# Attention kernel: opening re-ordered, outputs turned by VectorE, keys projected in four chunks

## The diff under test

Opening: GpSimd makes one small base pattern (`quad_base`), and VectorE zeroes `selectors` and copies the base in. The second rounded copy of the queries comes from VectorE rather than ScalarE. Value projections and reads of batch 0 are woven between the key splits and selections. The sum of the queries is taken in two halves, and it and the maximum stand at other places. Spreads: one DMA for each slot instead of four. Outputs: the products are written with gaps, so that each 25 queries start a block of 32 columns; VectorE turns that bank by 32x32 blocks, scales, masks and adds the residual in that layout, and residual and store move as four DMAs for each batch. `finish_outputs` no longer uses the shared bank. Keys: four pieces of 361 columns.

```diff
+    KPARTS = 4
+    KCOLS = SK // KPARTS
+    SPANS = 4
+    SPAN = SQ // SPANS
...
             def replicate(parity, source, slots):
-                for t in range(QUADS):
-                    for s in slots:
-                        sp.dma_start(k_parts[s:P:SLOTS, parity, t, 0:SK].bitcast(F32),
-                                     source[t:P:QUADS, :].bitcast(F32)).then_inc(k_replicated, 16)
+                for s in slots:
+                    sp.dma_start(k_parts[s:P:SLOTS, parity, :, 0:SK].bitcast(F32),
+                                 source[:].bitcast(F32)).then_inc(k_replicated, 16)
...
+            def by_spans(ap, b, c):
+                return row(ap, b).rearrange("(g r) (h c e) -> c r h g e", r=SPAN, h=HALVES, e=PAIR * DH)[c]
...
-            def store(b):
+            def store(b, parity):
                 sp.wait_ge(out_ready, b + 1)
-                sp.dma_start(row(out, b), x_rows(b)).then_inc(out_stored, 16)
+                for c in range(HALF_PAIRS):
+                    at = c * VCOLS
+                    sp.dma_start(by_spans(out, b, c), residual[at:at + SPAN, parity]).then_inc(out_stored, 16)
...
-            selected = selectors[:].bitcast(F32)
-            nc.gpsimd.memset(selected, 0.0).then_inc(selecting, 1)
-            pool.wait_ge(selecting, 1)
-            for kind, copies in (...):
-                nc.gpsimd.memset(selected[:, :, kind, :, copies], 1.0).then_inc(selecting, 1)
-            pool.wait_ge(selecting, 5)
-            for t in range(QUADS):
-                nc.gpsimd.affine_select(out=selectors[:, t], in_=selected[:, t], ...)
+            nc.gpsimd.memset(quad_base[:], 1.0).then_inc(base_step, 1)
+            pool.wait_ge(base_step, 1)
+            nc.gpsimd.affine_select(out=quad_base[:], in_=quad_base[:], compare_op=ALU.is_equal, fill=0.0, base=0,
+                                    pattern=[[-1, QUADS], [-QUADS, 32]], channel_multiplier=1).then_inc(base_step, 1)
...
-            OUTPUTS = (-1, 0)
-            KEYS = tuple((c, AFTER) for c in range(KCHUNKS))
-            VALUES = tuple((KCHUNKS + g, NEXT) for g in range(VGROUPS))
-            SIDE_WORK = tuple((step,) for step in VALUES + KEYS + (OUTPUTS,))
-            FIRST_SIDE_WORK = (((0, NEXT), (1, NEXT)), ((2, NEXT),), *((step,) for step in VALUES), KEYS[0:2], KEYS[2:])
+            KEYS = tuple((c, AFTER) for c in range(KPARTS))
+            VALUES = tuple((KPARTS + g, NEXT) for g in range(VGROUPS))
+            SIDE_WORK = tuple((step,) for step in VALUES + KEYS)
+            FIRST_SIDE_WORK = (((0, NEXT),), ((1, NEXT), (2, NEXT)), ((3, NEXT), VALUES[0]), VALUES[1:2], VALUES[2:3],
+                               (VALUES[3], KEYS[0]), KEYS[1:3], KEYS[3:4])
...
-                        o_ps[c * VCOLS:(c + 1) * VCOLS, half * PCOLS:(half + 1) * PCOLS],
+                        o_spans[c * VCOLS:(c + 1) * VCOLS, half, :, :, 0:SPAN],
...
-            def copy_outputs(b):
+            def turn_outputs(b):
                 dve.wait_ge(pv_done, UNITS * (b + 1))
-                v.tensor_copy(o_sb[:], o_ps[:, 0:HALVES * PCOLS]).then_inc(o_copied, 1)
+                v.transpose(turned[:].rearrange("p h j g w -> p (h j g w)"), o_ps).then_inc(o_copied, 1)
...
             def split_keys(b, parity, used):
                 max_keys(b, parity, used)
+                if not isinstance(b, int) or b > 1:
+                    turn_outputs(b - 2)
...
             def batch(b, parity, last=False, keys=True):
                 used = works_before(b)
-                copy_outputs(b - 1)
...
-                finish_keys(b + 1)
                 for g in range(VGROUPS):
                     finish_values(b + 1, 1 - parity, g, used + g)
-                    if g == 0:
-                        spread_queries(b + 1, 1 - parity)
+                    if g < 2:
+                        finish_keys(b + 1, g)
+                    elif g == 2:
+                        finish_outputs(b - 1, 1 - parity)
+                spread_queries(b + 1, 1 - parity)
...
             def first_batch():
-                for c in range(KCHUNKS):
+                read_keys(1, 0, 0)
+                max_queries()
+                for c in range(1, KPARTS):
                     read_keys(1, c, c)
...
+                for g in range(VGROUPS):
+                    finish_values(1, 1, g, used + g)
+                    if g in (0, 1):
+                        sum_queries(g)
+                    elif g == 2:
+                        mask_queries()
...
-                max_queries()
                 bound_scores(0, 0)
                 bound_scores(1, 1)
-                mask_queries()
+                sum_heads()
...
+            v.memset(selectors[:].bitcast(F32), 0.0).then_inc(selectors_zeroed, 1)
+            for kind, copies in (...):
+                ins = v.tensor_copy(selectors[:, :, kind, :, copies],
+                                    quad_base[:].unsqueeze(3).to_broadcast([P, QUADS, 32, 2]))
+            ins.then_inc(selectors_made, 1)
...
-            dve.wait_ge(selecting, 5 + QUADS)
...
             dve.wait_ge(bk_loaded, 16)
+            read_keys(0, 0, 0, False)
+            dve.wait_ge(q_relued, 2)
+            low_queries(slice(0, 1), slice(0, SQ))
+            for c in range(1, KCHUNKS):
+                read_keys(0, c, c, False)
```

More of the change, by code:

```diff
@@ L66, in attention @@
     KCHUNKS = SKP // BANK
+    KPARTS = 4
+    KCOLS = SK // KPARTS
+    assert KPARTS * KCOLS == SK and KCHUNKS <= KPARTS
     QB = 4
@@ L72, in attention @@
     assert QB * SQ <= BANK and 2 * QB * SQ <= SK and QGROUPS <= QUADS and QCOLS <= BANK and HALVES * PCOLS <= BANK
+    SPANS = 4
+    SPAN = SQ // SPANS
+    assert SPANS * SPAN == SQ and SPAN <= 32 and HALVES * PAIR * SPANS * 32 == BANK and VCOLS == 32
     EARLY_UNITS = VGROUPS // HALF_QUADS
@@ L245, in works_before @@
                 return 0
-            skipped = KCHUNKS if isinstance(b, int) and b == B - 1 else 0
+            skipped = KPARTS if isinstance(b, int) and b == B - 1 else 0
             return FIRST_WORKS + WORKS * (b - 1) - skipped
@@ L304, in _ @@
             sp.dma_start(x_sb[:], x.rearrange("b q d -> q b d")).then_inc(x_loaded, 16)
-            for ready, count, source, slots in ((q_relued, 2 * QGROUPS, q_high, (0, 1)), (q_split, 3, q_low, (2, 3))):
+            sp.wait_ge(q_relued, 2)
+            for ready, count, source, slots in ((q_high_ready, 1, q_high, (0, 1)), (q_split, 3, q_low, (2, 3))):
                 sp.wait_ge(ready, count)
-                for t in range(QUADS):
[L309 to L312, removed]
+                for n in slots:
+                    sp.dma_start(query_rep[n:P:SLOTS].rearrange("p t (g n) -> p t g n", n=QB * SQ).bitcast(F32),
+                                 source.bitcast(F32)).then_inc(q_replicated, 16)
             sp.wait_ge(first_evacuated, KCHUNKS + VGROUPS)
@@ L324, in batch @@
             def batch(b, parity, load=True, spread=True):
+                store(b - 1, 1 - parity)
                 if load:
@@ L419, in _, with spread_first @@
                 relu_queries(g)
-            for c in range(KCHUNKS):
+            def spread_first(c, quads):
                 end = min((c + 1) * BANK, SK)
-                for t in range(QUADS):
+                for t in quads:
                     act.wait_ge(first_k_selected, c * QUADS + t + 1)
-                    nc.scalar.activation(k_parts[:, 0, t, c * BANK:end], psum[:, K_SPREAD_BANKS[t], 0:end - c * BANK],
+                    nc.scalar.activation(k_parts[:, 0, t, c * BANK:end],
+                                         psum[:, K_SPREAD_BANKS[c][t], 0:end - c * BANK],
                                          ACT.Copy).then_inc(first_k_spread, 1)
@@ L435, in batch @@
                                          ACT.Exp, scale=SCALE).then_inc(probs_ready, 1)
+                    if isinstance(b, int) and b == 0 and u in LATE_SPREADS:
+                        spread_first(*LATE_SPREADS[u])
+            spread_first(0, range(QUADS))
+            spread_first(1, (0, 1))
             batch(0, 0)
@@ L456, in work, with project_keys @@
                     pe.wait_ge(work_free, index)
-            def project_keys(bank, parity, c):
-                end = min((c + 1) * BANK, SK)
+            def project_keys(bank, parity, at, to):
                 for m in range(0, P, VCOLS):
-                    mm = nc.tensor.matmul(bank[m:m + VCOLS, 0:end - c * BANK], wk_mixed[:, m:m + VCOLS],
-                                          keyT[:, parity, c * BANK:end], start=True, stop=True)
+                    mm = nc.tensor.matmul(bank[m:m + VCOLS, 0:to - at], wk_mixed[:, m:m + VCOLS],
+                                          keyT[:, parity, at:to], start=True, stop=True)
                 return mm
@@ L561, in side_work @@
                     k, ahead = step
[L562 to L567, removed]
+                    if keys or ahead == NEXT:
                         prepare(b + ahead, (parity + ahead) % 2, k, used)
@@ L576, in batch @@
```

(109 more changed lines are left out.)

208 lines of the change are left out of this document (116 added, 92 removed).

## The computation

```python
Q = jax.nn.relu(queries @ Wq + bq)
K = jax.nn.relu(keys @ Wk + bk)
V = jax.nn.relu(values @ Wv + bv)            # keys and values are both the context
scores = jnp.einsum('hbqd,hbkd->hbqk', Qh, Kh) * (1.0 / dh ** 0.5)
key_mask = jnp.sign(jnp.abs(jnp.sum(keys, axis=-1)))
scores = jnp.where(key_mask[None, :, None, :] == 0.0, NEG, scores)
attn = jax.nn.softmax(scores, axis=-1)
q_mask = jnp.sign(jnp.abs(jnp.sum(queries, axis=-1)))
attn = attn * q_mask[None, :, :, None]
out = jnp.einsum('hbqk,hbkd->hbqd', attn, Vh)
out = out.transpose(1, 2, 0, 3).reshape(B, Sq, D)
return out + queries
```

## Baseline

| | |
|---|---|
| median of 3 runs (lowest to highest) | 391.58 us (390.72 to 391.77) |
| the profiled execution | 391.2 us, span 389.4 us, mean granted TensorE clock 0.987 |
| busy share of the span | TensorE 95%, ScalarE 78%, VectorE 59%, GpSimd 4% |
| chain that ended last, by engine | TensorE 86%, VectorE 6%, issue 3%, GpSimd 2%, ScalarE 2% |
| key projections, L462 | 384 matmuls in 48 pieces, 49.2 us busy |
| transposes of outputs, L477 | 64 matmuls in 16 pieces, 10.3 us busy |
| copy of the output bank, L803 | 128x400, 16 times, mean 570 ns |
| exponentials, L434 | 384 times, 293.4 us busy |
| store of one batch | 1 DMA of 50 KB |

### Profiler output for the unedited kernel

One profiled execution on the slowest core, in us unless ns is written; L12 is line 12 of the kernel. 1 busy time (PEld: TensorE's weight loads), 2 busy tenths in 40 slices (PEclk: granted clock), 3 DMA queues, 4 the chain that ended last, 5 costly groups with the idle time before them and its releaser, 6 DMA issues.

```text
span 389.4 us, 16607 instructions
## 1 busy us (share of the span) xinstructions
PE 371.3 (95%) x6656; PEld 257.2 (66%) x6656; DVE 231.1 (59%) x717; ACT 305.6 (78%) x408; POOL 14.1 (4%) x25
## 2 busy tenths in 40 slices
PE   8889689999999999999999999999999997999994
PEld 5656457676766767676776767676776765677663
DVE  1977747484856657484856657484856756475111
ACT  2587737788888888888888888888888885888993
POOL 9500000000000000000000000000000000000000
PEclk9999969999999999999999999999999998999999
DMA  7683706354452617254462617254362615125000
GB/s 225 196 311 129 265 24 249 137 225 163 171 214 94 259 50 287 79 234 151 164 221 90 256 58 286 80 228 157 161 224 87 252 65 229 68 108 208 7 7 9
DMA packets 20964, 62.59 MB, mean 161 GB/s; under 512 B 4938, under 2 KB 10954, under 8 KB 20938
## 3 DMA queue, kind: packets, MB, share of 16 engines
q1 hardware_dynamic: 20218, 61.32, 41.9%
q10 hardware_dynamic: 720, 0.89, 0.7%
HBM read 13.73 MB, written 0.82 MB: 37 GB/s over the span
## 4 chain that ended last, share of the span: by engine, by line
PE 86%; DVE 6%; issue 3%; POOL 2%; ACT 2%; ACTq 0%; DVEq 0%; POOLq 0%
PE psum L528 34%; PE psum L513 27%; PE psum L470 12%; PE psum L462 11%; PE psum L477 2%; POOL selectors L363 2%; ACT probs L434 1%; DVE k_raw L736 1%; DVE k_cent L750 1%; DVE k_high L750 1%; DVE q_sum L890 1%; DVE k_parts L904 1%; DVE v_biased L772 0%; POOL selectors L356 0%; ACT k_parts L425 0%
## 5 line engine op out<-in xcount | busy, mean ns | idle before, releaser
L434 ACT ACTIVATE probs<-psum 128x800 f32<-128x800 f32 x384 | 293.4, 841 | 65.2 <-PE psum L513 65.2
L528 PE MATMUL psum<-probs,values 128*32 128x200 f32 x3072 | 156.3, 337 | 1.5 <-issue 0.9
L528 PEld LDWEIGHTS psum<-probs,values 128*32 128x32 f32 x3072 | 97.6, 111 | 51.5 <-issue 29.3
L513 PEld LDWEIGHTS psum<-query_bd,k_parts 64*128 64x128 f32 x1536 | 97.2, 189 | 48.1 <-issue 30.7
L513 PE MATMUL psum<-query_bd,k_parts 64*128 64x200 f32 x1536 | 121.1, 288 | 3.8 <-issue 2.0
L736 DVE TENSOR_SCALAR_CACHE_REDUCE k_raw<-psum,bk_sb 128x512 f32<-128x512 f32 (+1 forms) x48 | 34.3, 719 | 78.0 <-PE psum L462 78.0
L470 PE MATMUL psum<-wv_sb,keyT 128*32 128x129 f32 x1536 | 55.0, 277 | 0.8 <-DVE v_biased L772 0.8
L462 PE MATMUL psum<-keyT,wk_mixed 128*32 128x512 f32 (+1 forms) x384 | 49.2, 589 | 4.2 <-DVE k_raw L736 4.2
L779 DVE TENSOR_SCALAR values<-v_biased,keep 128x128 f32<-128x128 f32 x192 | 43.4, 283 | 6.9
L470 PEld LDWEIGHTS psum<-wv_sb,keyT 128*32 128x32 f32 x1536 | 38.4, 109 | 8.4 <-DVE v_biased L772 3.0
L772 DVE TENSOR_TENSOR v_biased<-psum,bv_sb 128x384 f32<-128x384 f32 x64 | 35.1, 549 | 0.0
(11 more groups left out here) (61 smaller groups left out, 96.9 us busy)
## 6 DMA issues: line engine op xcount, KB each, us to landing
k_parts<-k_high SPq DMA_DIRECT2D x120, 180.5 KB, 2.2
k_parts<-k_low SPq DMA_DIRECT2D x120, 180.5 KB, 2.2
keyT<-in_ctxT SPq DMA_DIRECT2D x15, 722.0 KB, 4.1
query_rep<-k_parts SPq DMA_DIRECT2D x16, 200.0 KB, 2.3
x_sb<-in_x SPq DMA_DIRECT2D x1, 800.0 KB
out<-x_sb SPq DMA_DIRECT2D x16, 50.0 KB
values<-in_xT ACTq DMA_DIRECT2D x1, 600.0 KB, 7.2
keyT<-in_ctxT SPq DMA_DIRECT2D x2, 256.0 KB, 4.2
```

Source lines behind the costliest of these rows:

```text
L434: nc.scalar.activation(probs[:, u % PROB_SLOTS], scores_ps[:, u % SCORE_SLOTS, :, 0:QCOLS], ACT.Exp, scale=SCALE).then_inc(probs_ready, 1)
L513: mm = nc.tensor.matmul(scores_ps[:, u % SCORE_SLOTS, j, n * TCOLS:(n + 1) * TCOLS], k_parts[rows, parity, t, kt * P:(kt + 1) * P], query_ ...
L528: mm = nc.tensor.matmul(o_ps[c * VCOLS:(c + 1) * VCOLS, half * PCOLS:(half + 1) * PCOLS], values[:, parity, kt, half * HALF_PAIRS + c, :], ...
```

## Expected

TensorE was taken to bound the steady batches, busy 23.95 of 24 us. 391.6 - 9.5 + 1 - 4 - 4.2 - 2 + 0.6 = 373.5 us, stated as 374.5 us for possible new waits, range 367 to 382 us.

## On the chip

The kernel now needs 2.7% less time.

The changed kernel takes 380.73 us (median of 4 runs, 379.28 to 381.43) against 391.15 us (4 runs) for the kernel before: ratio 0.9732, 95% interval 0.9698 to 0.9766, or 10.4 us less. The four runs differ by 2.2 us, with mean granted clocks from 0.980 to 0.995; the one with the highest clock (380.48 us) is not the fastest.

What follows compares the result with a forecast made beforehand.

Steps and rivals of the forecast that it cites:

- Transposes off TensorE: Steady batches: four transposes a batch leave TensorE, 15 of 16 pieces with 10.3 us busy, gaining about 9.5 us.
- A fourth key piece: Key projections on TensorE: no added column but one more start, 0.07 us for each of 15, costing 1 us.
- GpSimd's selectors leave the opening: Opening: selectors on GpSimd hold the chain until 10.08 us; ending earlier gains 3.5 us, plus 0.5 us for woven order.
- Maximum and sums of the queries: Batch 0: VectorE's maximum and query sum, moved and halved, should cost TensorE nothing, removing its 4.2 us stand.
- Clock after the stop: After batch 0's stop: granted clock 0.90 over 24 us against 1.00 later; 2.4 us gained, 2 counted.
- The end (shorter finish, store in four transfers): Kernel end: one turn and smaller operations, perhaps -0.4 us; store cut into four transfers of small pieces, +1 us.
- The way to the slower side: Turn behind fourth key read: TensorE stands 1.5 us in 15 batches, clock 0.90; about 396 us; slower had chance 0.06.

## Review

### Why the prediction was right in direction and 6 us too low

The prediction said 374.5 us, 367 to 382; the kernel takes 380.7 us. The main cause of the gain is as forecast in kind: TensorE is the limit of the steady batches, and a batch went from 21.90 to 21.07 us, 9.2 us over eleven batches and most of the 10.4 us measured. Its parts were sized wrongly, and two costs took back much of what was won: one of 4.2 us that the forecast had at nothing, and one of about 2.6 us that it had at 0.6. Most items below start with a term of the forecast sum.

- **Transposes off TensorE, -9.5 us.** Right in mechanism, somewhat high in size. With four transposes a batch put back the period (the time of one steady batch) was 21.64 us, 0.58 more, and the kernel took 386.7 us. The forecast took their busy time, 0.64 us a batch; 0.58 us is what they hold back the next matmul, 8.7 us over 15 batches.
- **A fourth key piece, +1 us.** The sign was wrong, and no run shows the 0.07 us for each start. Four pieces of 361 columns need 4 x 0.62 = 2.48 us on TensorE, three need 0.88 + 0.88 + 0.72 = 2.48 us, so the extra start costs nothing that can be seen. With three pieces in the changed kernel, the period was 21.56 us and the time 386.8 us. The transposes had also filled the eighth cycle; with nothing in their place that cycle is 2.00 us long on TensorE while ScalarE needs 2.25 us for its exponentials, so TensorE waits. Taking the transposes off thus brought 21.90 - 21.56 = 0.34 us a batch with three pieces, and the fourth piece brought 0.49 us more, since it spreads the same work over all eight cycles. The two steps of the change need each other. I had looked at ScalarE's mean load (19.87 of 24 us), not at its load in a single cycle.
- **What neither holds.** 21.90 - 21.64 = 0.26 us a batch went without being the transposes' own time. In the kernel before, VectorE first finishes the outputs from the shared bank and then copies the next ones at 212.40 us, 0.9 us after the last products. The copy ends at 212.97 us and the next batch's products start at 213.06, 0.79 us behind the start of the value projection ahead of them; one batch earlier it was 0.97 us, where it is 0.69 us in other cycles. That accounts for most of the 0.26 us, but it was read, not run.
- **GpSimd's selectors leave the opening, -4 us.** The first value products came only 1.7 us sooner in the profiled execution. With the opening unchanged they came anywhere from 24.92 to 27.37 us in six profiles (28.30 us before), so this term alone cannot be read to better than 1 us or so. What stands is the whole way to the end of batch 0: about 57.0 us before and 53.4 after, 3.5 us less, where the opening, the stop and the clock together were to give 10.2. GpSimd's work did go (its pattern is done at 1.4 instead of 10.1 us), but VectorE's part, until 5.93 us, stands before the re-ordered weights for TensorE's first projection. TensorE, which until then only runs 18 matmuls on a constant tile, stands 0.8 us for them, starts the queries at 6.16 instead of 5.41 us, and takes 3.51 instead of 2.68 us for the key projections. With the weights re-ordered first the queries started at 5.51 us, the key projections took 2.69 us and the kernel 379.2 us. The late start is due to the order; the 3.51 us is so only in part, as two profiles with the old order show 2.63 us.
- **Maximum and sums of the queries, -4.2 us.** The stop went; its work did not. TensorE's waits between 24 and 54 us are 1.9, 0.3, 0.7, 1.1 and 0.2 us in the changed kernel, 4.2 us in all, where before they were 0.5, 0.8 and 4.2 us, 5.5 in all. With the maximum moved behind batch 1's values one wait grew from 1.10 to 2.96 us, and batches 0 and 1 together, from the first value products on, took 52.3 us instead of 52.9; the kernel took 382.0 us. So the place of the maximum chose where TensorE stands, and hardly how long.
- **Clock after the stop, -2 us.** Seen in the profiled execution, where TensorE's granted clock is 1.00 instead of 0.90 from 50 to 74 us. Three other profiles with the same opening show 0.93 there, so it doesn't come in each execution.
- **What was left out, counted at nothing.** The spread of the query mask, which the new layout of the outputs needs, is 16 transfers of small pieces on SyncE's queue. They take it 12.3 us, and the residual loads, the next key load and the next key spread stand behind them; VectorE waits for them too. Batch 1 took 25.97 us. Without the mask's transfers (queries then unmasked) it took 21.09 us and the kernel 376.5 us. The prediction counted the engines' work there, and no queue.
- **The end (shorter finish, store in four transfers), +0.6 us.** Under-sized, it was +2.6 us. From output bank to last result VectorE and TensorE took 2.7 us before, and VectorE takes 2.1 us now; but from the first issue of the last store to the end it is 5.9 us instead of 2.8 us. With two of the four transfers issued by ScalarE it was 5.6 us, though the issues then took 2.47 instead of 3.18 us, so a second queue is no cure. What share the small pieces have stays open. The Trainium skill, DMA: Bandwidth & Descriptors, section "Issuing engines are not separate DMA queues", says that issuing from several engines saves only the sequencer's time to start transfers, usually little beside the transfer itself; the 0.3 us agree.
- **The way to the slower side**, VectorE's turn holding up TensorE, did not come: the changed kernel has no wait of TensorE from 122 to 311 us, and it is busy for all 189 us.

### What to carry to other kernels

Where two engines are both close to the limit, count their work for each cycle of the pipeline: side work of equal total is cheaper when it is in every cycle (0.49 us a batch here), and work that leaves one cycle may only hand it to the other engine. When a change cuts transfers into small ones, count the issues on their queue, and what stands behind them, as if the queue were an engine. In an opening, put first what the limiting engine needs first.

### What the runs showed of the hardware

A transfer of 25 short pieces of 64 bytes from SBUF to SBUF holds SyncE's queue for about 0.7 us (16 in 12.30 us), while a key load of 722 KB is issued in 0.49 us (1.64 us for another one of the same trace). So the number of bytes says little of what a transfer costs the queue.

TensorE's clock after stops: before, behind the wait of 4.2 us, the granted clock was 0.50 from 50 to 55 us, the lower level of 1.2 GHz, and eight instructions of a key piece took 1.93 instead of 1.06 us. Shorter stops do it in some executions and not in others. Behind a wait of 1.86 us the value projections took 0.87 us in the profile of the changed kernel, with the clock at 1.00; behind the same wait, 1.85 us, they took 1.35 us with the four transposes put back and 1.52 us with the maximum moved, with a granted clock of 0.66 from 35 to 40 us in both.

VectorE beside GpSimd: splitting the first keys took VectorE longer while GpSimd was at work. VectorE's timeline of the kernel before, where GpSimd was busy for 4.15 us of 10 to 15 us:

```profile
12.98 1.42 DVE L750 TENSOR_SCALAR k_high<-k_raw,k_max 128x1444 fp32r<-128x1444 f32 x1
14.33 2.08 DVE L750 TENSOR_SCALAR k_cent<-k_raw,k_max 128x1444 f32<-128x1444 f32 x1
```

and of the changed kernel, with GpSimd idle in that stretch:

```profile
12.49 0.97 DVE L788 TENSOR_SCALAR k_high<-k_raw,k_max 128x1444 fp32r<-128x1444 f32 x1
13.38 0.96 DVE L788 TENSOR_SCALAR k_cent<-k_raw,k_max 128x1444 f32<-128x1444 f32 x1
```

The same two operations take 1.93 instead of 3.50 us. The Trainium skill, SBUF — State Buffer, section "SBUF: two separate sides", describes a port pair that a GpSimd instruction and some VectorE instructions, those in a 2-port mode among them, take in turn, so that the other stands still. The rows fit that, but they don't show the mode, and no run here isolated it. Both operations stand on the chain of the kernel before, so the 1.57 us are a part of what the opening gained, whatever their cause.
